# A block of routed experts, windowed attention and routed experts on eight cores: tiles turned by TensorE in place of transposing transfers, scaling on GpSimd, finish in slot order

## The chip, the cores and the metric

The kernel runs on the eight cores of one Trainium2 chip. Each core works on its own four sequences and no core waits for another. Time is device time in microseconds (us), that of the slowest core.

## The reference

The input x has 32 sequences of 2048 tokens with 1024 features. Three sublayers follow each other, each on a layernorm of x without learned weights:

```
x = x + 0.5 * ffn(layernorm(x))      # routed: one of 8 experts per token
x = x + attn(layernorm(x))           # 16 heads of 64, window of 3 blocks of 128 tokens
x = x + 0.5 * ffn(layernorm(x))      # the same router and experts again

ffn:  probs = softmax(x @ router_w + router_b);  e = argmax, gate = max
      y = gate * (x @ expert_w[e] + expert_b[e])
attn: query block n sees key blocks n-1, n, n+1 where |key - query| <= 128
      out = softmax(q k^T / 8) v;  y = out @ w_proj + b_proj
```

## The kernel before

A core has 8192 tokens in 64 blocks of 128. All five engine programs are written out by hand, in five functions, and each engine works through its list in order; semaphores tie them. There are five parts.

*Routing.* For each block SyncE loads x (`load_xa`, three buffers), VectorE takes the statistics (`stats`), ScalarE normalises (`norm0`), and SyncE issues a transposing transfer of the block (L966), so that TensorE can multiply it by the router (`logits`). After four blocks `route1` finds each token's expert, `ranks` counts on TensorE, `route2` gives each token a slot in a list of 71 pages of 128 slots, each page of one expert. GpSimd scatters the normalised tokens to their slots in DRAM (`xs`). Between the scatters it loads the expert weights, 16 pieces that are cast from four to two bytes on the way.

*First experts.* For each page SyncE issues a transposing transfer from `xs` (L927), TensorE runs 16 matmuls of 512 columns (L388), VectorE adds the bias (L623), ScalarE's queue stores the page to `ys`.

*Attention.* The experts' weights make room for those of attention. A step u is four heads of one block, so a block is four steps and there are 256 steps; `U0` and `U1` add steps for what goes ahead and comes after. In a step TensorE runs scores for two pairs of heads (L416, and the mask by L424), one unit of Q and K (L443), one of V or of the output projection (L449, L456), and P times V of three steps before (L470). The units share two banks of PSUM. VectorE takes the least value (L638; the scores are negated), ScalarE the exponential (L772), VectorE the reciprocal of the sum and scales the four heads' probabilities (L649), and SyncE turns them by a transposing transfer (L950). Layernorm blocks are turned the same way (L938 for attention's input, L944 for the second router). GpSimd gathers each token's expert result, adds the projection's bias (L861) and scatters to the second list. Every 16 steps `route1` and `route2` run in one piece on VectorE.

*Reload.* After attention the expert weights are read and cast again.

*Second experts.* As the first, and in token order each block's results are gathered by slot (`yg`, L855), multiplied by the gate, added to x (`combine`, L631) and stored.

Of the kernel before, what the change touches and what calls it, by code (L numbers as in the profile page):

```python
# [18 lines left out]
NBLK = NSEQ * NB  # L19
# [11 lines left out]
U0, U1 = -20, 4 * NBLK + 16  # L31
# [6 lines left out]
def fill_units():  # L38

    out = []  # L40
    for u in range(U0, U1):
        g, j = (u + 12) // 8, (u + 12) % 8
        if 0 <= g < NBLK // 2:
            out.append((u, "qk", (g, j)))
            if j in (1, 2, 5, 6):
                i = (1, 2, 5, 6).index(j)
                out.append((u, "v", (2 * g + i // 2, i % 2)))
        for half, at in ((0, LAG + 4), (1, LAG + 5)):
            if (u - at) % 4 == 0 and 0 <= (u - at) // 4 < NBLK:
                out.append((u, "proj", ((u - at) // 4, half)))  # L50
    return out


UNITS = fill_units()
UNIT_AT = {(kind, which): i for i, (_, kind, which) in enumerate(UNITS)}
BY_ACT = [0]
BY_DVE = [0]
for _u, _kind, _w in UNITS:
    BY_ACT.append(BY_ACT[-1] + (_kind != "proj"))
    BY_DVE.append(BY_DVE[-1] + (_kind == "proj"))  # L60

# [49 lines left out]
def build_nc():  # L111
# [3 lines left out]
    k.y_d = nc.dram_tensor("y", [NT, DM], F32, kind="ExternalOutput").ap()  # L115
# [11 lines left out]
    k.x2_d = nc.dram_tensor("x2", [NT, DM], BF16, kind="ExternalOutput").ap()  # L127
# [61 lines left out]
    k.rec = sb("rec", [128, 4, 4], F32)  # L189
    shared = len(held)  # L190
# [15 lines left out]
    k.wv = sb("wv", [128, KC, DM], BF16)
    k.wp = sb("wp", [128, KC, DM], BF16)
# [17 lines left out]
    k.ps = ps.__enter__()  # L225

# [13 lines left out]
    k.s_x2T = sems("xn2_T", 2)  # L240
    k.s_x3T = sems("xn3_T", 2)
    k.s_pT = sems("p_T", 4)
    k.s_x2o = sems("x2_out", 4)
    k.s_x2i = sems("x2_in", 3)
    k.s_yg = sems("yg_in", 3)
# [10 lines left out]
    k.s_rk = sem("ranks")  # L256
    k.s_rt = sem("slots")
# [4 lines left out]
    k.s_yc = sem("combined")  # L262
# [8 lines left out]
    k.s_e = sem("score_exp")  # L271
    k.s_pn = sem("p_normed")
# [22 lines left out]
def logit_cols(m):  # L295
    return 512 * (m % 2 if m < NBAT else 7)


def rank_cols(m):
    return 512 * (2 + m % 2) if m < NBAT else 512 * 7 + 256  # L300


def pages_after(b):

    return min(NPAGE, BAT * (b // BAT + 1) + NE - 1)


def combine_plan():

    plan, done = [[] for _ in range(NPAGE)], 0  # L310
    for i in range(NPAGE):
        while done < NBLK and (pages_after(done) + 2 <= i or i == NPAGE - 1):
            plan[i].append(done)
            done += 1
            if i < NPAGE - 1:
                break
    return plan


COMBINE = combine_plan()  # L320
# [23 lines left out]
def tensor_program(q, k):  # L344
    t = q.e

    def logits(m, b, src):

        j = b % BAT
        if j == 0:  # L350
            q.wait_ge(k.s_rt, m - 1 if m < NBAT else m)
        at = logit_cols(m) + NE * j
        for kk in range(KC):
            i = t.matmul(k.ps[:, at:at + NE], src[:, kk, :], k.rw[:, kk, :], start=(kk == 0), stop=(kk == KC - 1))  # L354
        i.then_inc(k.s_lg, 1)

    def ranks(m):

        q.wait_ge(k.s_oh, m + 1)
        q.wait_ge(k.s_rt, m - 1)  # L360
        at = rank_cols(m)
# [8 lines left out]
        i.then_inc(k.s_rk, 1)  # L370
# [3 lines left out]
    def experts(c):  # L374
        q.landed(k.s_tab[2 * c + 1:2 * c + 2], 0)
        v = offsets.load(k.tabrow[0:1, c, 0:1])
        for i in range(NPAGE):
            q.landed(k.s_xsT, c * NPAGE + i)
# [3 lines left out]
            n = c * NPAGE + i  # L382
# [44 lines left out]
    def unit(i):  # L427
        _, kind, which = UNITS[i]
        out = 5 + i % 2
        if i >= 2:  # L430
            if UNITS[i - 2][1] == "proj":
                q.wait_ge(k.s_ud, BY_DVE[i - 2] + 1)
            else:
                q.wait_ge(k.s_ua, BY_ACT[i - 2] + 1)
        if kind == "qk":
            g, j = which
            f0 = 2 * (j // 2) + 8 * (j % 2)
            for blk in (2 * g, 2 * g + 1):
                q.landed(k.s_x2T, blk)
# [20 lines left out]
    def pv(u):  # L460
        b, qd = u // 4, u % 4
        ch = chunks_of(b)
        q.landed(k.s_pT, u)
# [13 lines left out]
    for b in range(NBLK + 3):  # L477
        if b < NBLK:
            q.landed(k.s_xaT, b)
            logits(b // BAT, b, k.xnaT[:, b % 2, :, :])  # L480
        if b >= 6 and b % 4 == 2:
            ranks(b // BAT - 1)
    experts(0)
    for u in range(U0, U1):
        here = STEP_UNITS[u]
        if 0 <= u < 4 * NBLK:
            scores(u, 0)
        if here:
            unit(here[0])
        if 0 <= u < 4 * NBLK:  # L490
            scores(u, 1)
        for i in here[1:]:
# [3 lines left out]
        if (u - 13) % 4 == 0 and 0 <= (u - 13) // 4 < NBLK:  # L496
            b = (u - 13) // 4
            q.landed(k.s_x3T, b)
            logits(NBAT + b // BAT, b, k.xn3T[:, b % 2, :, :])
        if (u - 27) % 16 == 0 and 0 <= (u - 27) // 16 < NBAT:  # L500
            ranks(NBAT + (u - 27) // 16)
# [6 lines left out]
def vector_program(q, k):  # L508
# [3 lines left out]
    def stats(which, n, src):  # L512
        j = turn[0] = 1 - turn[0]
        v.bn_stats(k.mv6[:, j, 0:6], src[:, 0:512])  # L514
        v.bn_stats(k.mv6[:, j, 6:12], src[:, 512:1024])
        v.drain()  # L516
# [23 lines left out]
    def route1(m):  # L540
# [3 lines left out]
        q.wait_ge(k.s_lg, BAT * (m + 1))  # L544
        q.wait_ge(k.s_ex, m - 1)
        at = logit_cols(m)
        v.tensor_tensor(lg, k.ps[:, at:at + BAT * NE], bat(k.rb[:, :]), op=ALU.add)
        v.drain()
        v.tensor_reduce(k.b4[:, :], lg, axis=AX.X, op=ALU.max)
        v.drain()  # L550
        v.tensor_tensor(lg, lg, per(k.b4[:, :]), op=ALU.subtract).then_inc(k.s_ls, 1)
        v.drain()
        v.scalar_tensor_tensor(k.key[:, :, :], lg, 0.0, desc, op0=ALU.is_ge, op1=ALU.mult)
        v.drain()
        v.tensor_reduce(k.b4[:, :], k.key[:, :, :], axis=AX.X, op=ALU.max)
        v.drain()
        v.tensor_tensor(oh, desc, per(k.b4[:, :]), op=ALU.is_equal).then_inc(k.s_oh, 1)

    def route2(m):
# [3 lines left out]
        q.wait_ge(k.s_rk, m + 1)  # L563
        at = rank_cols(m)
# [502 lines left out]
```

## Time and profile before

| | |
|---|---|
| median of 3 runs | 3106.4 us (3036.0 to 3114.5) |
| the profiled execution | 3066.8 us, span on its slowest core 3065.1 us |
| the other cores in it | 2999.8 to 3046.2 us |
| TensorE busy | 1965.4 us, 64% |
| VectorE busy | 1704.7 us, 56% |
| ScalarE busy | 1069.9 us, 35% |
| GpSimd busy | 419.8 us, 14% |
| transfers | 472.68 MB in 834464 packets, 750610 of these under 512 bytes |

A profile is read from one execution. Times count from the first instruction. A busy engine is one that executes an instruction; matmuls overlap each other, so the duration of one is longer than the pace of a row of them. The share of the transfer engines is the mean over the core's 16; packets that overlap can take it a little over 1. "Landing" is the time from a transfer's issue until its data are there.

### The profile page before, as it was taken

What the parts mean: (1) busy time and instruction counts of PE and PEld (TensorE: products, weight loads), DVE (VectorE), ACT (ScalarE), POOL (GpSimd) and SP (SyncE); (2) the same over time, 40 slices, a digit from 0 to 9 for tenths busy, and PEclk for the clock granted to TensorE, in tenths of its full rate; (3) what the DMA queues carried; (4) which work ended last, traced back from release to release, by engine and by line L of the source; (5) the groups of instructions that cost most, each with busy time, mean ns of one, the idle gap of its engine ahead of it and who ended that gap; (6) DMA issues with size and microseconds to landing.
All of it is one profiled execution on the core that took longest, in us unless ns stands there. A gap on an engine that the chain in (4) does not pass through costs nothing.

```text
span 3065.1 us, 52059 instructions; the slowest of 8 cores (2999.8 to 3065.1 us)
## 1 busy us (share of the span) xinstructions
PE 1965.4 (64%) x15168; PEld 1096.0 (36%) x15168; DVE 1704.7 (56%) x4078; ACT 1069.9 (35%) x3169; POOL 419.8 (14%) x366
## 2 busy tenths in 40 slices
PE   0000000999279898888998889888898207655554
PEld 0000000444155555555555555555554103222211
DVE  2232322333148888888888888888887303333223
ACT  3232321000046566556565556665556100000000
POOL 1111111000121111111111111111100200111111
PEclk9999999999689999999999999999998558787877
DMA  8767675566956776576675666766655598999999
GB/s 179 177 162 184 163 174 101 141 152 153 177 102 135 142 136 150 135 146 139 139 147 135 145 141 133 147 140 144 142 109 119 105 171 169 216 196 179 215 178 251
DMA packets 834464, 472.68 MB, mean 154 GB/s; under 512 B 750610, under 2 KB 750740, under 8 KB 829460
## 3 DMA queue, kind: packets, MB, share of 16 engines
q1 hardware_dynamic: 775316, 285.01, 49.0%
q0 software_dynamic: 29216, 113.54, 17.0%
q10 hardware_dynamic: 29664, 70.79, 8.1%
q8 instruction: 139, 2.28, 0.3%
q14 instruction: 129, 1.06, 0.1%
HBM read 210.50 MB, written 121.11 MB: 108 GB/s over the span
## 4 chain that ended last, share of the span: by engine, by line
PE 40%; DMA 23%; DVE 11%; DVEq 9%; issue 5%; ACT 5%; another core or an unknown queue 4%; SPq 1%; ACTq 1%; POOL 0%; POOLq 0%
PE PS L388 11%; PE PS L443 9%; PE PS L456 7%; DMA xa<-x 6%; DMA xsT<-xs 5%; DMA yg<-ys,slot 5%; PE PS L449 4%; DVE mv L514 3%; DVEq L658 3%; PE PS L424 3%; DVEq L516 3%; DMA ys<-yst 3%; PE PS L416 2%; DMA xnaT<-xna 2%
## 5 line engine op out<-in xcount | busy, mean ns | idle before, releaser
L388 PE MATMUL PS<-wk,xsT 128*128 x2272 | 552.7, 408 | 339.3 <-DMA xsT<-xs 177.7
L772 ACT ACTIVATE p<-PS,nmin 128x384 bf16<-128x384 f32 (+1 forms) x1024 | 572.9, 565 | 397.0 <-DVE nmin L638 395.9
L443 PE MATMUL PS<-xnT,wqk 128*128 128x256 bf16 x4096 | 510.4, 280 | 72.0 <-DMA xnT<-xn 72.0
L638 DVE TENSOR_REDUCE nmin<-PS 128x2 f32<-128x768 f32 (+1 forms) x512 | 467.8, 914 | 97.6 <-PE PS L424 96.2
L388 PEld LDWEIGHTS PS<-wk,xsT 128*128 128x128 bf16 x2272 | 235.4, 104 | 655.7 <-issue 431.8
L443 PEld LDWEIGHTS PS<-xnT,wqk 128*128 128x128 bf16 x4096 | 409.2, 101 | 132.7 <-issue 72.5
L623 DVE TENSOR_TENSOR yst<-PS,eb_sb 128x512 bf16<-128x512 f32 x284 | 182.7, 685 | 455.8 <-PE PS L388 324.1
L736 ACT ACTIVATE lnv<-mva,cf_sb 128x1 f32<-128x1 f32 x192 | 55.7, 290 | 809.8 <-DVE mva L518 809.8
L354 PE MATMUL PS<-rw_sb,xnaT 128*128 128x8 bf16 x512 | 22.7, 168 | 483.5 <-DMA xnaT<-xna 483.5
L649 DVE TENSOR_SCALAR p<-p,rec 128x384 bf16<-128x384 bf16 (+1 forms) x1024 | 315.6, 371 | 20.9 <-issue 1.3
L449 PE MATMUL PS<-wv,xnT 128*128 128x512 bf16 x1024 | 242.9, 380 | 20.2 <-ACT vtok L784 19.9
L456 PE MATMUL PS<-wp,aT 128*128 128x512 bf16 x1024 | 248.8, 387 | 4.5 <-ACT aT L799 4.5
L416 PE MATMUL PS<-kT,qT 64*128 64x384 bf16 (+2 forms) x1312 | 173.3, 295 | 99.9 <-ACT p L772 99.5
L772 ACT ACTIVATION_READ_ACCUMULATOR p<-PS,nmin 128x1 f32 x1024 | 203.7, 199 | 0.0
L424 PE MATMUL PS<-cb_sb 128*128 128x256 bf16 (+1 forms) x1024 | 199.3, 277 | 0.0
L354 PEld LDWEIGHTS PS<-rw_sb,xnaT 128*128 128x128 bf16 x512 | 19.0, 104 | 487.1 <-issue 487.1
L631 DVE SCALAR_TENSOR_TENSOR yo<-yg,gate,x2c 128x1024 f32<-128x1024 bf16 x64 | 81.7, 1279 | 191.1 <-DMA yg<-ys,slot 191.1
L855 POOL DMA_INDIRECT ysg<-ys,slot x64 | 62.6, 978 | 872.8 <-DVE x L656 805.1
L861 POOL TENSOR_TENSOR x<-x,bproj_sb 128x1024 bf16<-128x1024 bf16 x64 | 138.4, 2163 | 286.2 <-DVE xn L522 285.9
L666 DVE TENSOR_TENSOR x<-x,PS 128x512 bf16<-128x512 bf16 x128 | 87.9, 687 | 99.5 <-PE PS L456 99.5
L855 POOL DMA_INDIRECT yg<-ys,slot x64 | 67.8, 1059 | 543.4 <-DMA ys<-yst 290.7
L449 PEld LDWEIGHTS PS<-wv,xnT 128*128 128x128 bf16 x1024 | 96.6, 98 | 126.2 <-issue 34.1
(84 smaller groups left out, 1841.5 us busy)
## 6 DMA issues: line engine op xcount, KB each, us to landing
ys<-yst ACTq DMA_DIRECT2D x142, 256.0 KB, 4.4
xa<-x SPq DMA_DIRECT2D x64, 512.0 KB, 6.0
wk<-ew POOLq DMA_DIRECT2D x32, 1024.0 KB, 16.9
xb<-x SPq DMA_DIRECT2D x64, 512.0 KB, 4.3
y<-yo ACTq DMA_DIRECT2D x64, 512.0 KB, 10.5
x<-x SPq DMA_DIRECT2D x64, 256.0 KB, 2.5
x2c<-x SPq DMA_DIRECT2D x64, 256.0 KB
eb_sb<-eb POOLq DMA_DIRECT2D x4, 1024.0 KB, 69.6
```

The source lines that it names most:

```text
L388: m = t.matmul(bank(k, 2 * (n % 3) + half), k.xsT[:, n % 3, kk, :], aps[2 * kk + half], start=(kk == 0), stop=(kk == KC - 1))
L416: t.matmul(bank(k, 2 * pair + sub, 128 * j, 128 * n), k.qT[rows, f, 128 * (b % 6):128 * (b % 6) + 128], k.kT[rows, f, 128 * at:128 * (at + ...
L424: m = t.matmul(out, k.cb[:, 256:384], k.cb[:, a:a + w], start=False, stop=True, skip_group_check=True)
L443: m = t.matmul(bank(k, out, 256 * a, 256), k.wqk[:, kk, 128 * (f0 + a):128 * (f0 + a + 1)], k.xnT[:, g % 2, kk, :], start=(kk == 0), stop= ...
L449: m = t.matmul(bank(k, out), k.xnT[:, b // 2 % 2, kk, 128 * (b % 2):128 * (b % 2) + 128], k.wv[:, kk, 512 * half:512 * half + 512], start= ...
L456: m = t.matmul(bank(k, out), k.aT[:, b % 2, kk, :], k.wp[:, kk, 512 * half:512 * half + 512], start=(kk == 0), stop=(kk == KC - 1))
L623: v.tensor_tensor(k.yst[:, n % 3, 512 * half:512 * half + 512], bank(k, 2 * (n % 3) + half), aps[half], op=ALU.add).then_inc(k.s_bias, 1)
L638: v.tensor_reduce(k.nmin[:, u % 4, 2 * pair:2 * pair + 2], bass.AP(k.ps, 1024 * pair, [[4096, 128], [512, 2], [1, w]]), axis=AX.X, op=ALU. ...
L649: m = v.tensor_scalar(x, x, k.rec[:, u % 4, h:h + 1], None, op0=ALU.mult)
L772: a.activation(k.p[:, u % 4, w * h:w * (h + 1)], bank(k, h, 0, w), AF.Exp, bias=k.nmin[:, u % 4, h:h + 1], scale=-1.0, accum_out=k.sums[:, ...
L855: p.indirect_dma_start(dst, None, k.ys_d, bass.IndirectOffsetOnAxis(k.slot[:, c, b:b + 1], 0)).then_inc(sems[b % len(sems)], 16)
L861: p.tensor_tensor(x, x, k.bproj[:, :], op=ALU.add).then_inc(k.s_xbp, 1)
```

## The change

Transposing transfers are gone. Every 128x128 tile is turned by TensorE: the tile is the stationary operand, an identity matrix the moving one. For the probabilities this writes two-byte numbers into PSUM, which a VectorE copy takes to SBUF; the layernorm tiles go through four-byte PSUM, half of them copied by VectorE, half by ScalarE. Pages and the first router's blocks are turned eight tiles at a time and copied by ScalarE. The units of attention now include these turnings, logits and ranks, and share three banks of PSUM.

The scaling of the probabilities moves from VectorE to GpSimd. Attention's routing is cut into parts (`choose`, `place`), of which one is put in each of several steps. In the first routing part x is loaded five blocks deep, and the normalised blocks have twelve buffers.

While the first experts run, the cast weights are copied back to DRAM (`wkc`), and are read from there again as the buffers of attention come free; this read needs no cast. The second experts finish in slot order: each token's number and gate are scattered to its slot too (`meta`), each page gathers its tokens' x by number, and the finished page is scattered to y.

The core of the diff:

```diff
 LAG = 3
-U0, U1 = -20, 4 * NBLK + 16
+TURN = 2
+R_XA = 5
+R_XNA = 12
+U0, U1 = -20, 4 * NBLK + 27
...
+NUNIT = 3
+def unit_bank(i):
+    return 5 + i % NUNIT
...
+        if kind == "t":
+            old, pair = which
+            n = 2 * len(chunks_of(old // 4))
+            q.wait_ge(k.s_pn, old + 1)
+            for j in range(n):
+                at = 128 * (pair * n + j)
+                m = t.transpose(k.pt[:, 1024 * out + 128 * j:1024 * out + 128 * j + 128], k.p[:, old % 4, at:at + 128], ident)
+        elif kind == "t2":
+            b, half = which
+            q.wait_ge(k.s_xn[1], b + 1)
+            for j in range(4):
+                at = 512 * half + 128 * j
+                m = t.matmul(bank(k, out, 128 * j, 128), k.xn2[:, b % 2, at:at + 128], ident, start=True, stop=True)
...
     def recip(u):
         q.wait_ge(k.s_e, 4 * u + 4)
-        v.reciprocal(k.rec[:, u % 4, :], k.sums[:, u % 4, :])
-        v.drain()
-        w = 128 * len(chunks_of(u // 4))
-        for h in range(4):
-            x = k.p[:, u % 4, w * h:w * (h + 1)]
-            m = v.tensor_scalar(x, x, k.rec[:, u % 4, h:h + 1], None, op0=ALU.mult)
-        m.then_inc(k.s_pn, 1)
+        q.wait_ge(k.s_pn, u - 3)
+        v.reciprocal(k.rec[:, u % 4, :], k.sums[:, u % 4, :]).then_inc(k.s_rc, 1)
+        if route_part(u + 1, "P"):
+            v.drain()
...
+        if kind == "t":
+            old, pair = which
+            n = 2 * len(chunks_of(old // 4))
+            q.wait_ge(k.s_pv, old - 3)
+            at = 1024 * unit_bank(i)
+            m = v.tensor_copy(k.pT[:, old % 4, pair * n:pair * n + n, :], k.pt[:, at:at + 128 * n])
...
+    def norm_p(u):
+        w = 128 * len(chunks_of(u // 4))
+        q.wait_ge(k.s_rc, u + 1)
+        for h in range(4):
+            x = k.p[:, u % 4, w * h:w * (h + 1)]
+            m = p.tensor_scalar(x, x, k.rec[:, u % 4, h:h + 1], 1.0, op0=ALU.mult, op1=ALU.mult)
+        m.then_inc(k.s_pn, 1)
...
+    def gather_x2(i):
+        q.wait_ge(k.s_ix, 1 + sum(a <= i for a, _ in GROUPS[1:]))
+        q.wait_ge(k.s_z, i - 3)
+        p.indirect_dma_start(k.x2g[:, i % 4, :], None, k.x2_d,
+                             bass.IndirectOffsetOnAxis(k.ix[:, i:i + 1], 0)).then_inc(k.s_x2g[i % 4], 16)
+    def scatter_y(i):
+        q.wait_ge(k.s_bias, 2 * (NPAGE + i) + 2)
+        p.indirect_dma_start(k.y_d, bass.IndirectOffsetOnAxis(k.ix[:, i:i + 1], 0), k.yo[:, i % 3, :],
+                             None).then_inc(k.s_y[i % 3], 16)
...
     for i in range(NPAGE):
         page(0, i)
+        if i < 16:
+            q.wait_ge(k.s_wk[i], 16)
+            y.dma_start(k.wkc_d[i], k.wk[i][:, :]).then_inc(k.s_wc[i], 16)
```

TensorE in one attention step of an inner block, before. L424 is the mask, L470 is P times V:

```order
L416 MATMUL PS<-kT,qT 128x384 x2
L424 MATMUL PS<-cb_sb 128x2x128 x2
L443 MATMUL PS<-xnT,wqk 128x256 x16
L416 MATMUL PS<-kT,qT 128x384 x2
L424 MATMUL PS<-cb_sb 128x2x128 x2
L456 MATMUL PS<-wp,aT 128x512 x8
L470 MATMUL PS<-pT,vtok 64x128 x12
```

And now, a step with a V unit; PT is the same PSUM read as two-byte numbers, and L490 turns the probabilities of two steps before:

```order
L467 MATMUL PS<-kT,qT 128x384 x2
L475 MATMUL PS<-cb_sb 128x2x128 x2
L490 MATMUL PT<-cb_sb,p 128x128 x6
L519 MATMUL PS<-xnT,wqk 128x256 x16
L467 MATMUL PS<-kT,qT 128x384 x2
L475 MATMUL PS<-cb_sb 128x2x128 x2
L496 MATMUL PS<-cb_sb,xn 128x128 x4
L490 MATMUL PT<-cb_sb,p 128x128 x6
L525 MATMUL PS<-wv,xnT 128x512 x8
L547 MATMUL PS<-pT,vtok 64x128 x12
```

Two turnings of six tiles stand in each step, one right behind the first scores; four tiles of a layernorm block come in two steps of four, and four for the second router in two.

VectorE in two attention steps, before:

```order
L638 TENSOR_REDUCE nmin<-PS 128x2
L644 RECIPROCAL rec<-sums 128x4
L649 TENSOR_SCALAR p<-p,rec 128x384 x4
L638 TENSOR_REDUCE nmin<-PS 128x2
L666 TENSOR_TENSOR x<-x,PS 128x512
```

And now:

```order
L787 TENSOR_REDUCE nmin<-PS 128x2
L817 COPY pT<-PT 128x768
L794 RECIPROCAL rec<-sums 128x4
L787 TENSOR_REDUCE nmin<-PS 128x2
L827 CAST xn3T<-PS 128x512
L817 COPY pT<-PT 128x768
L840 TENSOR_TENSOR x<-x,PS 128x512
```

The four scalings are gone, and a copy out of PSUM follows each of the two reductions.

GpSimd in attention, now, around the second list's scatters (the rows without L1105 and L1086 stood there before):

```order
L1105 TENSOR_SCALAR p<-p,rec 128x384 x8
L1111 TENSOR_TENSOR x<-x,bproj_sb 128x1024
L1078 DMA xs<-xn,slot 9088x1024
L1086 DMA meta<-meta_sb,slot 9088x2
L1105 TENSOR_SCALAR p<-p,rec 128x384 x4
L1078 DMA xs<-xn,slot 9088x1024
L1086 DMA meta<-meta_sb,slot 9088x2
L1105 TENSOR_SCALAR p<-p,rec 128x384 x4
L1082 DMA ysg<-ys,slot 128x1024
```

Four scalings lead each step, and the gathers, scatters and the addition stand behind them.

## Rows read from the trace of the kernel before

**Rows 1.** Windows by stage: length, each engine's busy time, clock, transfer share, GB/s:

```profile
0.00:535.80 535.80, 28.92 (x736) 25.16 (x736) 167.46 (x713) 145.00 (x337) 73.81 (x88) 1.00 0.70 163
535.80:786.60 250.80, 247.04 (x1136) 111.58 (x1136) 91.43 (x142) 0.00 (x0) 1.13 (x2) 1.00 0.62 147
786.60:856.90 70.30, 0.02 (x1) 0.05 (x2) 9.54 (x20) 1.18 (x4) 12.39 (x10) 0.50 1.05 182
856.90:2415.80 1558.90, 1383.77 (x12160) 835.33 (x12160) 1262.90 (x2968) 923.73 (x2828) 251.24 (x181) 0.96 0.64 135
2415.80:2542.20 126.40, 0.00 (x0) 0.02 (x1) 4.07 (x29) 0.00 (x0) 13.46 (x22) 0.50 0.95 155
2542.20:3065.10 522.90, 305.62 (x1136) 123.86 (x1136) 169.26 (x206) 0.00 (x0) 67.77 (x64) 0.80 1.07 201
```

**Rows 2.** TensorE in order of time, one attention step: start, length, instructions:

```profile
1710.82 0.34 PE L416 MATMUL PS<-kT,qT 64*128 64x256 bf16 x4
...
1711.32 1.91 PE L443 MATMUL PS<-xnT,wqk 128*128 128x256 bf16 x16
1713.16 0.34 PE L416 MATMUL PS<-kT,qT 64*128 64x256 bf16 x4
...
1713.66 1.89 PE L456 MATMUL PS<-wp,aT 128*128 128x512 bf16 x8
...
1715.94 0.34 PE L416 MATMUL PS<-kT,qT 64*128 64x256 bf16 x4
```

**Rows 3.** Waits in attention: who waited for whom, total, times, longest:

```profile
PE PS L416 <- ACT p L772: 99.5, 114, 2.5
...
PE PS L354 <- DVE gate L603: 36.2, 14, 2.8
```

**Rows 4.** GpSimd and VectorE in order of time, in attention:

```profile
1701.05 2.12 POOL L861 TENSOR_TENSOR x<-x,bproj_sb 128x1024 bf16<-128x1024 bf16 x1 [5.03 <-DVE xn L522]
...
1702.13 1.83 DVE L649 TENSOR_SCALAR p<-p,rec 128x384 bf16<-128x384 bf16 x4
...
1707.76 1.01 DVE L649 TENSOR_SCALAR p<-p,rec 128x384 bf16<-128x384 bf16 x4
```

**Rows 5.** Groups by form in attention: count, busy us, mean ns, idle before:

```profile
L638 DVE TENSOR_REDUCE nmin<-PS 128x2 f32<-128x768 f32 x448 | 424.4, 948 | 76.1 <-PE PS L424 75.0 <-issue 0.5
```

**Rows 6.** All engines in order of time, in the routing stage:

```profile
225.90 7.16 SPq L966 DMA_TRANSPOSE xnaT<-xna  x1
233.11 0.62 SPq L916 DMA_DIRECT2D xa<-x  x1
...
237.13 0.69 DVE L514 BATCH_NORM_STATS2 mv<-xa 128x6 f32<-128x512 f32 x1 [7.58 <-DMA xa<-x]
...
238.11 0.36 PE L354 MATMUL PS<-rw_sb,xnaT 128*128 128x8 bf16 x8 [10.19 <-DMA xnaT<-xna]
...
240.21 1.24 ACT L750 ACTIVATE xna<-xa,nmi,inv 128x1024 bf16<-128x1024 f32 x1 [0.18 <-issue]
```

**Rows 7.** Transfer queues, 100 to 500 us: packets, MB, share; then an issue:

```profile
q1 hardware_dynamic: 62112, 39.86, 37.1%
q0 software_dynamic: 5962, 27.00, 30.8%
...
xa<-x SPq DMA_DIRECT2D x50, 512.0 KB, 6.0
```

**Rows 8.** Transfer queues, 540 to 780 us, the first experts:

```profile
q1 hardware_dynamic: 71808, 17.83, 39.4%
q10 hardware_dynamic: 9751, 17.78, 23.0%
```

**Rows 9.** Transfer queues and gathers, 2560 to 3060 us: the second experts:

```profile
q10 hardware_dynamic: 18771, 50.45, 37.2%
...
yg<-ys,slot POOLq DMA_INDIRECT x64, 14.8
```

**Rows 10.** The chain of waits, 780 to 870 us: start, length, what:

```profile
827.59 29.05 DMA xnT<-xn
```

More of the change, by code:

```diff
@@ L295, in logit_cols @@
 def logit_cols(m):
-    return 512 * (m % 2 if m < NBAT else 7)
+    return 512 * (m % 2)
 def rank_cols(m):
[L300 to L320, printed above, removed]
+    return 512 * (2 + m % 2)
+GROUPS = [(0, 8), (8, 40), (40, NPAGE)]
 class ExpertOffsets:
@@ L438, in unit @@
             for blk in (2 * g, 2 * g + 1):
-                q.landed(k.s_x2T, blk)
+                for half in range(2):
+                    unit_out(q, k, UNIT_AT["t2", (blk, half)])
             q.landed(k.s_wb[j % 2:j % 2 + 1], 0)
@@ L462, in pv @@
         ch = chunks_of(b)
-        q.landed(k.s_pT, u)
+        for pair in range(2):
+            unit_out(q, k, UNIT_AT["t", (u, pair)])
         q.wait_ge(k.s_at, u // 2)
@@ L495, in tensor_program @@
             pv(u - LAG)
[L496 to L501, printed above, removed]
+    q.wait_ge(k.s_ua, BY_ACT[-1])
+    q.wait_ge(k.s_ud, BY_DVE[-1])
     experts(1)
@@ new lines, in take_ranks, with route1, route2, route_part @@
+    def take_ranks(at):
+        return v.tensor_tensor(k.rk[:, :, :], k.ps[:, at:at + (BAT + 1) * NE], bat(k.cnt[:, :], BAT + 1), op=ALU.add)
+    def route1(m):
+        for part in range(6):
+            choose(m, part)
+            if part < 5:
+                v.drain()
+    def route2(m):
+        for part in range(13):
+            place(m, part)
+            if part < 12:
+                v.drain()
+    def route_part(u, where):
+        for (r, at), part in PARTS.items():
+            if at == where and (u - r) % 16 == 0 and 0 <= (u - r) // 16 < NBAT:
+                m = NBAT + (u - r) // 16
+                if part < 5:
+                    choose(m, part + 1)
+                else:
+                    place(m, part - 4)
+                return True
+        return False
@@ L668, in vector_program, with evict_all, alone @@
+    def evict_all(u, at, last):
+        for i in STEP_UNITS[u, at]:
+            kind, which = UNITS[i][2:]
+            if by_dve(kind, which) and (kind == "proj") == last:
+                evict(i)
+    def alone(u):
+        for where in ("X", "Y"):
+            route_part(u, where)
+            v.drain()
     for i in range(5):
         q.landed(k.s_c[i:i + 1], 0)
+    v.memset(k.mz[:, :], 0.0).then_inc(k.s_mz, 1)
+    v.tensor_copy(k.meta[:, :, :], cf(k, "tok"))
     route_reset()
-    for b in range(NBLK + 3):
+    for b in range(NBLK + 4):
@@ L684, in vector_program @@
     for i in range(NPAGE):
-        bias(0, i)
+        bias(i)
     v.drain()
@@ L720, in vector_program @@
     q.landed(k.s_tab[3:4], 0)
+    tokens(0)
+    gated_bias(0)
     for i in range(NPAGE):
-        bias(1, i)
-        for b in COMBINE[i]:
-            combine(b)
+        if i == 2:
+            tokens(1)
+            tokens(2)
+        if i + 1 < NPAGE:
+            gated_bias(i + 1)
+        finish(i)
 def scalar_program(q, k):
@@ L802, in scalar_program, with evict_xa @@
         q.landed(k.s_c[i:i + 1], 0)
-    for b in range(NBLK + 3):
+    def evict_xa(b):
+        q.wait_ge(k.s_tp, b + 1)
+        q.wait_ge(k.s_lg, b - 1)
+        at = 1024 * (4 + b % 2)
+        a.copy(k.xnaT[:, b % 2, :, :], k.pt[:, at:at + 1024]).then_inc(k.s_xe, 1)
+    for b in range(NBLK + 4):
         if b < NBLK:
```

666 lines of the change are left out of this document (409 added, 257 removed).

## The prediction

> **What bounds the kernel now.** I read the split of the span into its stages first, then the instructions in order of time inside two of them, the waits, and the transfer queues of three stages. The windows [rows 1] show six stages on the slowest core, with different limits. The routing stage (0 to 535.8 us) has no busy engine: TensorE 28.92 us, VectorE 167.46 us, the transfer engines at 0.70. Its rows in order of time [rows 6] show why: SyncE needs 7.16 us to issue one transposing transfer, the next load of x goes out only behind it (233.11), and VectorE sits 7.58 us until its load has landed. The first expert stage (250.8 us) is TensorE: 247.04 us busy. A gap of 70.3 us follows. Attention (1558.9 us) is TensorE with VectorE close behind: 1383.77 and 1262.90 us busy, granted clock 0.96. Then 126.4 us without one matmul, transfer engines at 0.95: the expert weights are read again. The second expert stage (522.9 us) is the transfer engines at 1.07, TensorE busy 305.62 us only.
>
> An undisturbed attention step [rows 2] lasts 5.12 us on TensorE (1710.82 to 1715.94): scores, one Q or K unit, scores, one projection or V unit, P times V. Logits add 0.36 us per block, 0.09 per step: 5.21. 256 steps of it are 1334 us; 225 us of the stage are its ramp, its tail, waits and time at the lower clock. Of the waits, 99.5 us are for the exponentials and 36.2 us for a routing burst on VectorE [rows 3].
>
> **The change, part by part.** The sum is made against the profiled execution, 3066.8 us (span 3065.1 and 1.7 around it). The median of the three runs shown, 3106.4, stands 1.3% above it, the lowest 1.0% below.
>
> *Price of one turned tile.* No 128-wide matmul with a 128x128 stationary tile stands in the trace. Eight with 8 columns take 0.36 us [rows 6], at most 45 ns each; 16 with 256 columns, shown as 1.91 us, move TensorE on by 1.84 (1711.32 to 1713.16), 115 ns each; eight with 512, shown as 1.89, by the same 0.07 less, 1.82 or 228 ns each [rows 2]. The line through the two long forms gives 59 ns at 128 columns; I take 60, with 45 and 115 as bounds.
>
> *Routing stage.* Removed: 64 transposing transfers and their place in SyncE's queue; x is loaded five deep in place of three. A transposed piece costs 21 ns of an engine: in the first expert stage queue 1 carries only such pieces, 39.4% of 16 engines over 240 us for 71,808 [rows 8]. A tile is 1,024 pieces, 1.35 us of all 16. In 400 us of this stage queues 1 and 0 took 37.1% and 30.8% [rows 7], 272 us for 50 blocks, 5.43 each; less 1.35 that is 4.1 per block, 261 us for 64. That is the new floor. ScalarE gains one 1,024-wide eviction per block, at the price of its 1.24 us activation [rows 6]: some 3.7 us per block with its four small ones, under the floor; the eight turned tiles lie beside it. If the evictions had no cover the stage would be 64 x 1.24 = 79 us longer. With 90% of the transfer engines, 25 us to start and 40 for the last route, the tables and the last scatters: 355 us, bounds 310 and 420. **-181 us.**
>
> *First expert stage.* TensorE has 247.04/71 = 3.48 us per page [rows 1] and gains eight tiles, 0.48: 3.96, 281 us. ScalarE evicts a page in 1.24 us and was idle here. The first 18 pages carry a new copy of 1 MB of weights to DRAM each, on the queue of the page loads. At 23.0% of 240 us for 17.78 MB [rows 8], 3.1 us per MB, a page then needs 0.8 + 0.8 + 3.3 = 4.9 us of transfers: 18 x 0.9 = 17 us more, and 4 to begin. 302 us, bounds 285 and 345. **+51 us.**
>
> *Gap before attention.* The transposing transfer of 29.05 us on the chain [rows 10] goes, but Q and K weights and the gathered rows still come through GpSimd's one queue: 58 us. **-12 us.**
>
> *Attention, TensorE.* Per step 12 tiles of probabilities, and per block 16 of the two layernorms, 4 per step: 16 x 0.06 = 0.96 us on the path. 6.17 us per step, 1580 us. The 225 us around the steps lose some 60 (routing in parts, the wait for gates [rows 3] and the low clock after it) and gain 15 for a tail of eleven more steps: 180. **1760 us, +201.** With the bounds of the tile, 1700 and 1980.
>
> *Attention, VectorE.* It loses four scalings per step, 1.01 us [rows 4], 259 us. It gains 512 copies of 128x768 out of PSUM: between 0.50 us (two of those scalings' 384 columns, 2-byte, from SBUF) and 0.95 us (the least-value reduction over the same 768 columns of PSUM [rows 5]); in between I take 0.70, 358 us. Half the layernorm evictions, 128 at 512/768 of that reduction, add 81. 1443 of 1760 us, 82% as now (81%). VectorE: DVE Perf Modes (the Trainium skill, section on the perf-mode tier table) has a 16-bit copy out of PSUM at up to two elements a cycle; by it the copy is near the low bound, and VectorE at 76%.
>
> *Attention, GpSimd.* 1,024 scalings of 384 columns. Below, VectorE's 0.25; above, 384/1024 of its own two-input addition of 2.12 us [rows 4], 0.80. I take 0.6: 614 us on top of 251.24, and 64 more scatter issues. It hides while it fits: the reciprocals come some 2 us into the next step (0.5 of scores, a reduction of 0.95, a copy of 0.70), the scaled tiles are wanted 0.5 us into the step after, 6.7 us. So a scaling may take some 1.1 us. Queued behind it on GpSimd are the gathers and the bias addition, wanted a block later.
>
> *Gap before the second expert stage.* Seven of 18 MB are read ahead under attention, 11 after the last scores, PV and projection: 11 x 3.3 = 36 us, beside the tail. What is late next is the path of the last route: eight scatter issues, their landing, then 9,088 pieces of 8 bytes of token numbers ahead of the first page on SyncE's queue, 12 us at 21 ns a piece. 45 us, bounds 30 and 90. **-81 us.**
>
> *Second expert stage.* A page is one load and one gather of 0.26 MB and a scattered store of 0.52 MB. Queue 10 paid 186 us for 50.45 MB of stores (37.2% of 500 us) [rows 9], 3.7 us per MB: 3.9 per page, 275 us; at the first stage's 3.1 it is 231. TensorE has 281. Two limits alike never overlap wholly, and only three pages are in flight: 4.5 us per page, 320 us, bounds 285 and 470. **-203 us.**
>
> Sum: -181 + 51 - 12 + 201 - 81 - 203 = -225. 3066.8 - 225 = 2842; towards the median of the runs I say **2850 us**.
>
> **Rivals.** (a) *GpSimd's scaling takes over the attention step.* The chain exponential, reciprocal, four scalings, turning, copy, PV has two steps. From 1.1 us on, each 0.1 us costs 0.4 x 256 = 102 us; at 1.4 us attention is 2060 us and the kernel no faster, about 3140; at 2.12 us GpSimd has 9.7 us of work per step (251.24 and 64 more issues spread over 256) and the kernel is at 3750. For it: no scaling by GpSimd is in the trace, and four of VectorE's took 1.83 us in place of 1.01 while GpSimd ran its addition [rows 4], so the two hold each other up. Against: a scaling has one wide input, the addition two. 10%.
> (b) *VectorE binds attention*: copies at 0.95 us, and three instructions per block behind a GpSimd one. 1570 us of work at 85% is 1850, with 0.45 us of holding per step 1960: 3040. 12%.
> (c) *The second expert stage waits for its gathers.* A page's gather goes out only after the finish three pages before. At the 14.8 us to landing that such gathers take now [rows 9], and 5 for issue and two VectorE passes, three pages take 19.8 us: 470 us, 2990 in all. For it: SyncE, GpSimd and the stores share the transfer engines. Against: those 14.8 us were under transposing transfers. 12%.
> (d) *All goes better*: the tiles fill TensorE's waits (attention 1640), the last stage is TensorE alone (281), routing 315: 2640. 8%.
> (e) *A turned tile is much slower than a plain matmul of its width.* Each 10 ns more is 3,968 x 0.01 = 40 us; from 132 ns a tile the kernel is slower by 2%, 3128. For it: nothing in the trace turns a tile on TensorE. Against: even 256 columns took 115 ns. 3%. TensorE: Matmul & The Clock Gate (the Trainium skill, Part 4 on the transpose) gives some 275 ns for one within a kernel; taken as a pace that would be 1091 us in place of 238, and 3695 in all.
>
> **How the numbers follow.** The forecast's own case has 55%, 2740 to 2940. The range 2700 to 3030 takes in (c), half of (b) and the near part of (d), and leaves out (a), (e). A difference of 2% is about what a measurement of this kernel can tell from no change. Faster by more: 55 + 8 + 12 and half of (b), 81%. Within: the rest of (b) and 3 of (a), 9%. Slower: the rest of (a) and (e), 10%.
>
> **What would show it.** Right: the routing stage near 355 us with the transfer engines over 0.9; 16 tiles of near 60 ns per attention step and a step of 6.2 to 6.6 us; GpSimd's scalings under 1.1 us; a gap of some 45 us; a second expert stage near 320 us with TensorE busy near 88% of it. Wrong: a wait of the turning matmuls for GpSimd at each step (a), VectorE over 90% busy (b), the finishing passes waiting for gathers or stores (c), tiles at 130 ns and more (e).

## The result: slower by 3.3%, and all of it in attention

| | before | after |
|---|---|---|
| median of 10 runs each | 3067.6 us | 3155.7 us (3149.8 to 3255.1) |
| ratio | | 1.033 (95%: 1.030 to 1.037) |
| the profiled execution, its span | 3066.8, 3065.1 us | 3153.6, 3152.0 us (core 7) |
| transfers | 472.68 MB, 834464 packets | 315.96 MB, 113288 packets |
| VectorE, ScalarE, GpSimd busy | 1704.7, 1069.9, 419.8 us | 1791.7, 1353.6, 1142.1 us |

The forecast was 2850 us. A second set of runs of the changed kernel, beside the variants below, gave 1.030 (1.015 to 1.045). A part of the executions ran with one die at a lower clock; the ratios, and the times of the variants below, are of the others, while the medians in the table are of all runs.

Windows by stage of the kernel after, the answer to [rows 1]: length, busy time and instructions of TensorE, its weight loads, VectorE, ScalarE, GpSimd, then clock, share of the transfer engines, GB/s:

```profile
0.00:389.60 389.60, 87.91 (x1249) 74.69 (x1250) 167.49 (x715) 199.30 (x401) 73.76 (x88) 1.00 0.77 182
389.60:685.00 295.40, 282.85 (x1704) 143.88 (x1704) 90.21 (x140) 71.85 (x71) 0.00 (x0) 1.00 0.57 188
685.00:724.00 39.00, 0.06 (x2) 0.05 (x2) 4.82 (x13) 0.59 (x2) 6.37 (x8) 0.55 0.98 177
724.00:2774.20 2050.20, 1718.50 (x16106) 1094.95 (x16106) 1326.86 (x2635) 1009.45 (x2956) 888.82 (x1281) 0.92 0.15 48
2774.20:2838.50 64.30, 0.88 (x23) 0.80 (x24) 8.89 (x42) 0.91 (x2) 17.33 (x19) 0.50 0.88 180
2838.50:3152.00 313.50, 288.21 (x1704) 146.27 (x1704) 193.46 (x284) 71.47 (x71) 155.79 (x138) 0.95 0.71 233
```

| stage, us | before | forecast | after |
|---|---|---|---|
| routing | 535.8 | 355 | 389.6 |
| first experts | 250.8 | 302 | 295.4 |
| gap | 70.3 | 58 | 39.0 |
| attention | 1558.9 | 1760 | **2050.2** |
| gap | 126.4 | 45 | 64.3 |
| second experts | 522.9 | 320 | 313.5 |

Five stages together came to 1101.8 us where 1080 were forecast and 1506.2 stood before. Attention took 290 us more than forecast, and that turns the sign.

Who waited for whom in attention after, 790 to 2650 us, read as [rows 3]. TensorE's two largest waits are for ScalarE's copies of turned layernorm tiles:

```profile
PE PT L490 <- ACT xn3T L985: 154.8, 56, 3.3
PE PS L532 <- ACT xnT L980: 117.2, 57, 2.8
PE PT L490 <- ACT kT L997: 12.8, 14, 1.4
```

TensorE in order of time, parts of three steps of one block, read as [rows 2]; in brackets the idle time before and what ended it. L490 turns probabilities, L519 is the K or Q unit, L496 and L502 turn half a block of the second and of the third layernorm, L532 is the projection.

```profile
1605.37 0.50 PE L490 MATMUL PT<-cb_sb,p 128*128 128x128 bf16 x6
1605.70 1.91 PE L519 MATMUL PS<-xnT,wqk 128*128 128x256 bf16 x16
...
1608.04 0.39 PE L496 MATMUL PS<-cb_sb,xn 128*128 128x128 bf16 x4
1608.26 0.39 PE L502 MATMUL PS<-cb_sb,xn 128*128 128x128 bf16 x4
1608.76 0.49 PE L490 MATMUL PT<-cb_sb,p 128*128 128x128 bf16 x6
1611.32 1.89 PE L532 MATMUL PS<-wp,aT 128*128 128x512 bf16 x8 [2.07 <-ACT xnT L980]
...
1619.87 0.39 PE L475 MATMUL PS<-cb_sb 128*128 128x256 bf16 x2
1623.30 0.49 PE L490 MATMUL PT<-cb_sb,p 128*128 128x128 bf16 x6 [3.04 <-ACT xn3T L985]
```

ScalarE over the same time, and the VectorE rows that it waits for:

```profile
1609.36 0.58 ACT L969 ACTIVATE p<-PS,nmin 128x384 bf16<-128x384 f32 x1 [0.75 <-DVE nmin L787]
...
1610.49 0.58 ACT L980 CAST xnT<-PS 128x512 bf16<-128x512 f32 x1
...
1621.59 0.29 ACT L937 ACTIVATE lnv<-mva,cf_sb 128x1 f32<-128x1 f32 x1 [2.27 <-DVE mva L607]
...
1622.49 0.56 ACT L985 CAST xn3T<-PS 128x512 bf16<-128x512 f32 x1
```

```profile
1618.38 1.27 DVE L802 SCALAR_TENSOR_TENSOR x<-ysg,gate,xb 128x1024 bf16<-128x1024 bf16 x1
...
1621.29 0.21 DVE L607 BATCH_NORM_AGGREGATE mva<-mv 128x2 f32<-128x12 f32 x1
1621.41 0.66 DVE L840 TENSOR_TENSOR x<-x,PS 128x512 bf16<-128x512 bf16 x1
1621.99 0.95 DVE L787 TENSOR_REDUCE nmin<-PS 128x2 f32<-128x768 f32 x1
```

Each unit takes the bank of the unit three before it, and waits until that one is evicted. The projection at 1611.32 wants the bank of a turned half block (L496). That half was ready near 1608.4, but in ScalarE's list its copy (L980, 1610.49) stands behind both exponentials of the second pair, and these wait for VectorE's reduction. The step after next shows the same with L985, the copy of the third layernorm's half: it stands behind the logarithm L937 (1621.59), which waits for statistics that VectorE takes only after the residual (L802), and TensorE goes on at 1623.30 only. In both places the bank is wanted before the result.

### The profile page after: what moved, and what is told of

Same layout as the page of the kernel before. It is cut to its first block, busy times and chain, and to the rows that moved or that the text cites. A ratio compares the mean times of both kernels' runs of the same rounds, so it can differ in the third digit from the quotient of the medians.

```text
span 3152.0 us, 65452 instructions; the slowest of 8 cores (3092.1 to 3152.0 us)
## 1 busy us (share of the span) xinstructions
PE 2378.4 (75%) x20784; PEld 1460.6 (46%) x20784; DVE 1791.7 (57%) x3828; ACT 1353.6 (43%) x3503; POOL 1142.1 (36%) x1532
## 2 busy tenths in 40 slices
DMA packets 113288, 315.96 MB, mean 100 GB/s; under 512 B 24578, under 2 KB 24964, under 8 KB 105924
## 4 chain that ended last, share of the span: by engine, by line
PE 60%; DVE 11%; DMA 7%; issue 7%; ACT 6%; DVEq 5%; ACTq 2%; POOL 1%; another core or an unknown queue 1%; SPq 0%; POOLq 0%
PE PS L519 15%; PE PS L439 13%; PE PS L525 7%; PE PS L532 6%; PE PS L475 5%; PE PT L490 4%; PE PS L467 4%; PE PS L547 3%; DVE nmin L787 3%; DMA xpg<-xs 2%; DVE mv L601 2%; ACTq L938 2%; DVEq L605 2%; ACT p L969 2%; DMA ysg<-ys,slot 2%
## 5 line engine op out<-in xcount | busy, mean ns | idle before, releaser
L1105 POOL TENSOR_SCALAR p<-p,rec 128x384 bf16<-128x384 bf16 (+1 forms) x1024 | 567.3, 570 | 959.2 <-DVE rec L794 955.3
L519 PE MATMUL PS<-xnT,wqk 128*128 128x256 bf16 x4096 | 552.0, 294 | 3.6 <-ACT xnT L980 3.2
L519 PEld LDWEIGHTS PS<-xnT,wqk 128*128 128x128 bf16 x4096 | 420.7, 105 | 74.7 <-issue 5.0
L490 PE MATMUL PT<-cb_sb,p 128*128 128x128 bf16 x2944 | 258.9, 225 | 180.8 <-ACT xn3T L985 155.0
L532 PE MATMUL PS<-wp,aT 128*128 128x512 bf16 x1024 | 286.7, 431 | 118.6 <-ACT xnT L980 117.2
L1009 ACT COPY xsT<-PT 128x1024 bf16<-128x1024 bf16 x142 | 143.3, 1012 | 532.3 <-PE PT L417 218.1
L817 DVE COPY pT<-PT 128x768 bf16<-128x768 bf16 (+1 forms) x512 | 272.6, 532 | 64.7 <-PE PT L490 48.7
L490 PEld LDWEIGHTS PT<-cb_sb,p 128*128 128x128 bf16 x2944 | 196.9, 101 | 210.5 <-issue 203.9
L559 PE MATMUL PT<-cb_sb,xna 128*128 128x128 bf16 x512 | 64.8, 307 | 272.9 <-ACT xna L950 264.6
L747 DVE TENSOR_TENSOR yst<-PS,eb_sb 128x512 bf16<-128x512 f32 x142 | 91.5, 687 | 221.3 <-PE PS L439 221.3
L532 PEld LDWEIGHTS PS<-wp,aT 128*128 128x128 bf16 x1024 | 101.2, 106 | 242.1 <-issue 168.0
L937 ACT ACTIVATE lnv<-mva,cf_sb 128x1 f32<-128x1 f32 x192 | 55.9, 291 | 302.2 <-DVE mva L607 302.2
L559 PEld LDWEIGHTS PT<-cb_sb,xna 128*128 128x128 bf16 x512 | 49.5, 138 | 276.7 <-issue 276.7
```

Of the source, the lines that this page charges most:

```text
L490: m = t.transpose(k.pt[:, 1024 * out + 128 * j:1024 * out + 128 * j + 128], k.p[:, old % 4, at:at + 128], ident)
L519: m = t.matmul(bank(k, out, 256 * a, 256), k.wqk[:, kk, 128 * (f0 + a):128 * (f0 + a + 1)], k.xnT[:, g % 2, kk, :], start=(kk == 0), stop= ...
L532: m = t.matmul(bank(k, out), k.aT[:, b % 2, kk, :], k.wp[:, kk, 512 * half:512 * half + 512], start=(kk == 0), stop=(kk == KC - 1))
L817: m = v.tensor_copy(k.pT[:, old % 4, pair * n:pair * n + n, :], k.pt[:, at:at + 128 * n])
L1009: a.copy(k.xsT[:, n % 2, :, :], k.pt[:, at:at + 1024]).then_inc(k.s_pge, 1)
L1105: m = p.tensor_scalar(x, x, k.rec[:, u % 4, h:h + 1], 1.0, op0=ALU.mult, op1=ALU.mult)
```

## Experiments

Theory (banks): these two places in ScalarE's list, and the low clock behind the waits, are the loss. Rival: GpSimd's scaling slows the step, through VectorE or through the chain of probabilities. A second rival: TensorE is throttled for its load, whatever it waits for. All edits are to the kernel after. The variants ran on four chips, so each is compared by its ratio to the kernel before on its own chip.

| variant | us | ratio to before |
|---|---|---|
| the kernel after, again | 3148 | 1.030 (1.015 to 1.045) |
| scaling cut to 8 columns (the other 376 stay unscaled) | 3162 | 1.04 (two runs) |
| third layernorm's half ahead of the logarithm | 3070 | 1.01 (two runs) |
| second layernorm's half ahead of the exponentials | 2980 | 0.982 (0.971 to 0.994) |
| both halves ahead of the exponentials | 2903 | 0.957 (0.949 to 0.965) |
| both halves on VectorE | 3003 | 0.984 (0.978 to 0.990) |
| both ahead, logarithms a step later | 2897 | 0.948 (0.931 to 0.965) |
| ... and statistics a step later | 2824 | **0.925 (0.920 to 0.931)** |
| ... with the halves behind the exponentials again | 2970 | 0.97 (two runs) |
| logarithms later, scaling on VectorE | 2998 | 0.981 (0.966 to 0.996) |
| logarithms later, weights not copied | 2942 | 0.962 (0.950 to 0.974) |

**GpSimd's work taken away.**

```diff
-            x = k.p[:, u % 4, w * h:w * (h + 1)]
+            x = k.p[:, u % 4, w * h:w * h + 8]
```

> GpSimd scales 8 of each head's 384 columns: the rest of the probabilities stays without its factor, every wait and instruction remains. Theory (banks): GpSimd's 2.26 us per step lie beside the other engines and TensorE waited 6.4 us for them; VectorE gains what it was held up by, at most 30 us: 3120 to 3155. Rival (GpSimd's scaling slows the step through VectorE or the chain of probabilities): most of the 290 us that attention took over the forecast goes, 2870 us.

Two runs took 3156 and 3167 us, a little above the theory's 3155. The scaling group and TensorE's waits of this variant (count, busy us, mean ns of one, idle before), on its slowest core, 5:

```profile
L1105 POOL TENSOR_SCALAR p<-p,rec 128x8 bf16<-128x8 bf16 x920 | 227.9, 268 | 1132.2 <-DVE rec L794 1122.6 <-issue 9.2
```

```profile
PE PT L490 <- ACT xn3T L985: 151.8, 55, 3.3
PE PS L532 <- ACT xnT L980: 118.8, 56, 2.6
```

A scaling fell from 570 to 268 ns, and the two waits stand as they were. VectorE's work in attention fell too, from 1327 to 1256 us, so GpSimd's scaling does hold VectorE up, by some 70 us where 30 at most was expected; but the kernel became no faster. The rival falls.

**The third layernorm's half alone.**

```diff
             exp(u, 3)
+        if u % 4 == 0:
+            evict_all(u, 1)
         if (u + 20) % 4 == 0 and 0 <= (u + 20) // 4 < NBLK:
             ln_inv(1, (u + 20) // 4)
...
-        evict_all(u, 1)
+        if u % 4 != 0:
+            evict_all(u, 1)
```

> ScalarE's list only: in every fourth attention step (the one that turns the second half of a third-layernorm tile) the eviction of that half moves ahead of the logarithm and the exponential of the second layernorm, which wait for VectorE's statistics. Theory (banks): TensorE's 154.8 us of waits for this eviction go, and with them the low clock behind each (the Q or K unit at 2.80 in place of 1.91 us, 56 times, 50 us): 2950 us, and no faster than 3050 if another wait takes the place of half of it. Rival (GpSimd's scaling slows the step): no wait for this eviction decides anything, 3150 us within 1%. Rival (clock: the engine is throttled for its load, not for its waits): the waits go, 155 us, but the clock stays at 0.93: 3000 us.

3070 us: by the ratios some 75 us less than the kernel after, not the 200 of the theory; it lies a little past the 3050 that the theory gave for the case that another wait takes the place of half. The wait for L985 is gone, but waits for the K unit's copy, 13 us in the kernel after, have grown to 75:

```profile
PE PS L532 <- ACT xnT L980: 120.6, 57, 2.8
PE PS L525 <- ACT kT L997: 50.6, 41, 2.6
PE PT L490 <- ACT kT L997: 24.7, 24, 1.3
```

**The second layernorm's half alone.**

```diff
         evict_all(u, 0)
+        if u % 4 == 3:
+            evict_all(u, 1)
         if 0 <= u < 4 * NBLK:
             exp(u, 2)
...
-        evict_all(u, 1)
+        if u % 4 != 3:
+            evict_all(u, 1)
```

> ScalarE's list only: in every fourth attention step the eviction of the second half of a second-layernorm tile moves ahead of the exponentials of the second pair, which wait for VectorE's least values. Theory (banks): the 117.2 us that the projection waits for this eviction go, and the low clock behind it (projection 2.97 in place of 1.89 us, P times V 0.85 in place of 0.53, 57 times, 80 us): 2960 us, 3060 if half of it comes back as the next wait. Rival (GpSimd's scaling): 3150 us within 1%. Rival (clock by load): 3040 us.

2980 us. The wait for L980 fell to 8.6 us, and by the ratios some 155 us went with it, for the theory's 195; the other wait stood at 144.8.

**Both.**

```diff
         evict_all(u, 0)
+        if u % 4 in (0, 3):
+            evict_all(u, 1)
         if 0 <= u < 4 * NBLK:
             exp(u, 2)
...
-        evict_all(u, 1)
+        if u % 4 in (1, 2):
+            evict_all(u, 1)
```

> ScalarE's list only: both kinds of layernorm halves are evicted ahead of the second pair's exponentials. Theory (banks): both losses go, 270 us of waits and 130 of low clock: 2750 us, attention near 1650, a block of four steps near 25 us in place of 31.2, granted clock 0.95 or more. Rival (GpSimd's scaling): 3150 us within 1%. Rival (clock by load): 2880 us, the clock at 0.93.

2903 us, faster than the kernel before (its whole interval lies below 0.97): by the ratios the two edits add up (75 and 155, together some 235), but it is 150 us above the expectation. The stage's window, core 7:

```profile
722.30:2518.80 1796.50, 1623.20 (x16106) 1058.09 (x16106) 1314.90 (x2635) 1015.45 (x2956) 893.53 (x1281) 0.97 0.18 55
```

The same 16,106 instructions of TensorE are busy for 1623 us in place of 1718, at clock 0.97 in place of 0.92. The second rival falls: with the waits gone the clock came back, at a higher load (busy 90% of the stage in place of 84%).

**The same copies on VectorE**, ScalarE's order untouched.

```diff
-    return kind in ("proj", "lg", "rk", "t") or kind in ("t2", "t3") and which[1] % 2 == 0
+    return kind in ("proj", "lg", "rk", "t") or kind in ("t2", "t3")
```

> The changed kernel (3149 to 3156 us) with one edit: VectorE evicts both halves of the layernorm tiles, ScalarE none; no other order changes. Theory (what decides is that these evictions stand in ScalarE's list behind instructions that wait for VectorE, not which engine has more work): both waits go as in the run with both halves ahead, and VectorE has 81 us more in attention, some of it ahead of reductions: 2900 to 2980 us. Rival (VectorE's load binds attention): over 3050 us.

3003 us, slightly outside the 2980 of the theory and well under the rival's 3050. Giving VectorE more work gained some 150 us, since the copies no longer stand behind ScalarE's waits; in VectorE's own list they cause smaller ones (52.5 us at the projection, 43.6 at the turnings).

**What is left: logarithms, then statistics.** After both edits the V unit waits for the K copy (41.2 us, 39 times). First only the logarithms moved:

```diff
+        if (u + 19) % 4 == 0 and 0 <= (u + 19) // 4 < NBLK:
+            ln_inv(1, (u + 19) // 4)
+        if (u - 10) % 4 == 0 and 0 <= (u - 10) // 4 < NBLK:
+            ln_inv(2, (u - 10) // 4)
         if 0 <= u < 4 * NBLK:
             exp(u, 2)
...
-        if (u + 20) % 4 == 0 and 0 <= (u + 20) // 4 < NBLK:
-            ln_inv(1, (u + 20) // 4)
-        if (u - 9) % 4 == 0 and 0 <= (u - 9) // 4 < NBLK:
-            ln_inv(2, (u - 9) // 4)
```

> The order of the run with both halves ahead (2903 us), and on ScalarE the logarithm and exponential of the second and third layernorm one step later, behind that step's Q or K eviction, where VectorE's statistics are ready and their result is still in time. Theory (banks): what is left of TensorE's waits stands at the Q and K evictions (41.2 and 22.5 us, 11.6 for Q), which come late because ScalarE waits for the statistics ahead of them; 75 us of it and some 25 of low clock go: 2800 to 2830 us, a block near 25.5 us in place of 27.1. Rival (these waits are only the last of several for the same step): 2880 to 2910 us.

2897 us: the rival held. TensorE still waited for the K copy, 37.0 us on core 7 and 55.3 on core 3. The rows of VectorE above, of the kernel after, suggest why: residual, statistics and projection addition end near 1622 where the next scores were done near 1620.3, so the next reduction is late, and with it the exponentials and the copy behind them. On core 3 of this variant a reduction starts at 1603.33 in the same way, its scores done near 1602.0, and the V unit behind it waits 2.64 us for the K copy. So the statistics moved too:

```diff
-        route_part(u, "X")
-        v.drain()
-        stats(1, b, k.x1[:, b % 8, :], u)
+        alone(u)
...
+        if (u + 19) % 4 == 0 and 0 <= (u + 19) // 4 < NBLK:
+            route_part(u, "X")
+            v.drain()
+            stats(1, (u + 19) // 4, k.x1[:, (u + 19) // 4 % 8, :], u)
```

(and `stats(2, ...)` one step on).

> On top of the run with the logarithms a step later (2902 us): VectorE's statistics of the second layernorm move from the end of the step with the first residual into the step behind it, behind that step's reduction, copy and reciprocal; those of the third move one step on as well. Theory (what is left of the waits begins on VectorE: residual, statistics and projection addition, 3.9 us in one step, put the next step's first reduction 2 us late, so its exponentials, its K eviction and the V unit's bank): 1 us per block goes, 26.4 to 25.4 us: 2840 us. Rival (the burst only comes a step later): 2880 to 2920 us.

2824 us, 7.5% faster than the kernel before, and a little under the 2840 expected. Attention on its core 7, and the same core's last gap:

```profile
721.70:2410.80 1689.10, 1594.78 (x16106) 1046.60 (x16106) 1289.24 (x2635) 1021.65 (x2956) 893.41 (x1282) 0.98 0.19 59
2410.80:2462.90 52.10, 0.91 (x23) 0.82 (x24) 7.52 (x41) 0.91 (x2) 16.71 (x18) 0.50 0.91 194
```

**Is the first edit still needed?** The fastest variant with the halves evicted behind the exponentials again (the edit of "both" undone).

> The fastest run so far (2828 us: halves evicted ahead of the second pair's exponentials, logarithms and statistics a step later) with the first of its edits undone: ScalarE evicts the layernorm halves behind the exponentials again. Theory (two places, and both are needed): the wait for the half of the second-layernorm tile comes back, 117 us and some 80 of low clock, while the wait behind the logarithm stays away, since nothing that waits for statistics stands ahead of that eviction any more: 2960 to 3040 us. Rival (VectorE's statistics alone were the cause): 2830 to 2870 us.

2970 us, as the theory had it. TensorE's first wait is back (lines stand one lower in this file):

```profile
PE PS L532 <- ACT xnT L981: 118.5, 57, 3.0
```

No single order was the cause: ScalarE's list and VectorE's each cost their own part. A fourth bank for the units was not tried.

**Where the scaling belongs.**

```diff
-        v.reciprocal(k.rec[:, u % 4, :], k.sums[:, u % 4, :]).then_inc(k.s_rc, 1)
+        v.reciprocal(k.rec[:, u % 4, :], k.sums[:, u % 4, :])
+        v.drain()
...
+            m = v.tensor_scalar(x, x, k.rec[:, u % 4, h:h + 1], 1.0, op0=ALU.mult, op1=ALU.mult)
```

(and GpSimd's own scaling left out)

> On top of the run with the logarithms a step later: the four scalings of a step go back to VectorE, behind the reciprocal; GpSimd keeps its additions and transfers. Theory (TensorE and its banks decide; GpSimd's scaling is hidden): VectorE has 1.0 us per step more, 80% of attention in place of 65%, and its copies come later: 20 to 100 us above that run. Rival (GpSimd's scaling holds VectorE up or makes the chain of probabilities long): 60 us or more below it.

2998 us, 100 us above its base, the run with the logarithms a step later; the two intervals of the ratios just do not overlap. The 100 us are those of cores 0 to 3, which end last in both variants; cores 4 to 7 took some 2866 us in place of 2823, 40 more. The rival falls here too: the move of the scaling to GpSimd was a gain, of 40 to 100 us.

**What the copied weights buy.**

```diff
-            p.dma_start(k.wk[j][:, :], k.wkc_d[j]).then_inc(k.s_wk[j], 16)
+            p.dma_start(k.wk[j][:, :], k.ew_d[j]).then_inc(k.s_wk[j], 16)
```

(the two bias buffers likewise, and the 18 copies to DRAM left out).

> On top of the run with the logarithms a step later: the cast expert weights are not copied to DRAM in the first expert stage, and the second stage reads and casts them again from the inputs, as the kernel before did. Theory (the term of the forecast for the second gap): the first expert stage is 10 us shorter, the gap ahead of the second 65 us longer: 55 us above that run. Rival (the reading is hidden behind the last route either way): 10 us below it.

2942 us, 45 above its base; the intervals overlap, but the stages tell part of it. First experts and the second gap, without the copies:

```profile
387.80:669.70 281.90, 280.84 (x1704) 144.30 (x1704) 90.24 (x140) 71.75 (x71) 0.00 (x0) 1.00 0.42 131
...
2525.80:2619.30 93.50, 0.92 (x24) 0.80 (x24) 8.53 (x42) 0.91 (x2) 17.41 (x19) 0.50 0.97 140
```

In the base they are 295.4 and 56.3 us on core 3, as here: the copies cost 13 us, where 10 was expected, and give back 37 in the gap, where 65 was. Attention is 1814.8 us in place of 1799.9 and the second experts 327.4 in place of 315.6; why these two are longer is not shown.

The kernel after again, the base on one of the chips:

> The changed kernel itself, beside the other three on one chip: 3155 us within 1.5%, a base for them.

3148 us.

## Why the prediction was wrong, step by step

**The step that failed is this term of attention: "The 225 us around the steps lose some 60 [...] and gain 15 [...]: 180."** In the kernel after they grew to 470 (2050 less the forecast's 256 x 6.17), which took attention past the forecast's upper bound of 1980. The steps themselves were right: one without a wait takes 6.01 us (1613.59 to 1619.60). Beside the fastest variant, on core 7 of each, attention is 361 us longer with the same 16,106 instructions of TensorE: 332 us idle against 94, and 1718.5 us busy against 1594.8, so 238 us of waits and 124 in which the same work took longer, at clock 0.92 in place of 0.98. The two waits of the rows above, 154.8 and 117.2, cover the 238; the variant has small ones of its own. The forecast took away the old waits and the old low clock, and asked of the new evictions only what they cost the engine that does them, never where in its list they stand. No rival did either: (a) and (b) priced GpSimd and VectorE as engines, and the wait came from ScalarE, 49% busy in attention. VectorE was busy 65% of it, and TensorE waited 6.4 us for GpSimd in the whole run, so neither (a) nor (b) came.

A row of the kernel before pointed there, in the waits of its attention: ScalarE's logarithm already waited 181.8 us for VectorE's statistics (890 to 2350 us). The change put new evictions behind it.

```profile
ACT lnv L736 <- DVE mva L518: 181.8, 59, 3.6
```

**Right: the prices on the path.** Six turned tiles move TensorE on by 0.33 us (1605.37 to 1605.70), 55 ns each for a forecast of 60, so rival (e) falls. The length of one, from its start to its modelled end, is 225 ns in the mean. TensorE: Matmul & The Clock Gate (the Trainium skill, Part 4) has some 275 ns for one transpose within a kernel; that is near this length, and the trace disagrees with it as a pace. GpSimd's scaling took 570 ns (582 with 384 columns alone) for a forecast of 600, and was hidden.

**Off, but not on the path: VectorE.** Its copies took 532 ns in the mean, 549 for 128x768 and 417 for 128x512, not 700, so near the low bound. Between these two forms 256 more columns cost 132 ns; in the reduction over four-byte PSUM they cost 266 (954 less 688). VectorE: DVE Perf Modes (the Trainium skill, the perf-mode tier table) has a copy that reads PSUM at up to twice the basic rate, and the trace agrees. The scalings taken away were worth more than forecast, too: the forecast took the four that took 1.01 us [rows 4], but in the whole kernel before one took 371 ns in the mean, 316 us in all for 259. So attention's VectorE was busy 1326.9 us, not 1443. The group rows of the kernel after (mean ns behind the busy time; "+1 forms" takes in the shorter form):

```profile
L1105 POOL TENSOR_SCALAR p<-p,rec 128x384 bf16<-128x384 bf16 (+1 forms) x1024 | 567.3, 570 | 959.2 <-DVE rec L794 955.3
...
L490 PE MATMUL PT<-cb_sb,p 128*128 128x128 bf16 x2944 | 258.9, 225 | 180.8 <-ACT xn3T L985 155.0
...
L817 DVE COPY pT<-PT 128x768 bf16<-128x768 bf16 (+1 forms) x512 | 272.6, 532 | 64.7 <-PE PT L490 48.7
```

With these prices the forecast's attention of 1760 us is within reach: 1689 on core 7 and 1726 on the slowest core of the fastest variant.

**Routing**: 389.6 us for 355, inside its bounds of 310 and 420, but not for the reason given, so by luck. The transfer engines stood at 0.77, not over 0.9, though the thousands of small packets of [rows 7] were gone. Waits from 60 to 370 us:

```profile
ACT lnv L937 <- DVE mva L607: 103.7, 14, 7.6
DVE rk L703 <- PE PS L409: 85.2, 16, 7.3
```

Every four blocks VectorE waits 5 us for TensorE's counts and then places tokens, while ScalarE waits 7 us for the next block's statistics: a ring of three engines, some 21 us per four blocks, looks like the floor there. That was read, not tried.

**First experts**: 295.4 us for 302, with TensorE 282.85 busy, 3.98 us a page for 3.96. **The first gap** was 39.0 for 58, **the second** 64.3 for 45, inside 30 to 90. **Second experts**: 313.5 us for 320; rival (c) did not come. But the 4.5 us a page were made of two like limits, and the trace shows one: TensorE 92% busy, the transfer engines at 0.71. On core 7 of the fastest variant the stage took 288.1 us, near the 281 of rival (d). That the number came near is in part luck, and so is the sum of the five stages, where misses of +35, -19 and +19 us partly cancel.

## What to carry to other kernels

When evictions from a shared set of PSUM banks are added to an engine, look at what stands ahead of each in that engine's list and what that waits for: the bank is wanted as soon as the unit is done, even where the result is not. An engine at half load can hold up one at 84%, and the remedy is an order, not less work. Rows came near the prices of the instructions here; the waits around the steps need a term of their own for each new eviction.

## What the runs showed of the hardware that was not expected

TensorE mostly pays for a wait twice. Behind the wait of 2.60 us below, 16 matmuls of the Q unit took 2.80 us, against 1.91 elsewhere. The windows of that wait and of the unit behind it show the granted clock (the figure ahead of the last two): still 1.00 in the wait, then 0.65, so most of the unit ran at the lower of the two levels, 1.2 in place of 2.4 GHz.

```profile
1591.89 0.49 PE L490 MATMUL PT<-cb_sb,p 128*128 128x128 bf16 x6 [2.60 <-ACT xn3T L985]
1592.23 2.80 PE L519 MATMUL PS<-xnT,wqk 128*128 128x256 bf16 x16
```

```profile
1592.23:1594.96 2.73, 2.73 (x20) 1.82 (x18) 2.14 (x5) 1.04 (x4) 2.43 (x4) 0.65 0.66 251
...
1589.40:1591.80 2.40, 0.00 (x0) 0.00 (x0) 2.33 (x5) 1.22 (x4) 1.98 (x2) 1.00 0.77 227
```

It does not happen behind each: at 1611.32, behind 2.07 us, the projection took its usual 1.89. Counted on core 7 from 790 to 2650 us, 48 of the 56 K and Q units behind a wait for L985 took over 2.2 us, and 36 of the 57 projections behind a wait for L980; of the 183 units and 61 projections without such a wait, not one did. What decides it for a single wait stays open.

Cores with the same program differ: in the fastest variant six spans lie between 2735.3 and 2751.0 us, one at 2803.6 and one at 2825.9. On that last, core 5, TensorE's wait for the K copy was 33.7 us with a longest of 3.0, on core 0 of the same execution 7.0 and 0.8:

```profile
PE PS L525 <- ACT kT L998: 33.7, 26, 3.0
```

```profile
PE PS L525 <- ACT kT L998: 7.0, 14, 0.8
```

What makes single copies start late on one core and not on another stays open.
